# The burst of weighted values ahead of the burst of scores, and its copy ahead of the two row maxima, in a transformer of 22 stages

**Profiler page.** The page is one execution under the profiler, slowest core; times in us unless marked ns, Lnnn a source line. Parts: engine busy times, 40 slices in busy tenths (PEclk is TensorE's granted clock), DMA queues, the critical chain, the costliest instruction groups (busy, mean ns, idle before and its releaser), DMA issues.

```text
span 3211.0 us, 90706 instructions
## 1 busy us (share of the span) xinstructions
PE 3025.6 (94%) x29824; PEld 2681.5 (84%) x29824; DVE 2016.4 (63%) x5112; ACT 2290.3 (71%) x9240; POOL 1199.5 (37%) x1324
## 2 busy tenths in 40 slices
PE   6999998888889999999999999999899999899998
PEld 6888887777778888888888878888788888888888
DVE  5666666666666666666666656666566666666665
ACT  5777767767757777767777567777477777577775
POOL 2333354433433333443333333333233333333332
PEclk9999999999999999999999999999999999999999
DMA  3000000001000000000000000000000000000000
GB/s 101 0 3 2 0 1 11 0 1 34 17 18 1 20 8 0 24 8 1 20 8 16 8 9 9 18 1 17 15 1 20 8 0 21 10 1 1 2 0 14
DMA packets 39449, 36.11 MB, mean 11 GB/s; under 512 B 13008, under 2 KB 33744, under 8 KB 39088
## 3 DMA queue, kind: packets, MB, share of 16 engines
q1 hardware_dynamic: 39216, 33.14, 3.8%
HBM read 32.09 MB, written 1.05 MB: 10 GB/s over the span
## 4 chain that ended last, share of the span: by engine, by line
PE 70%; DVE 10%; issue 10%; ACT 7%; POOL 2%; DVEq 1%; DMA 0%; ACTq 0%; POOLq 0%; SPq 0%
PE score_ps L952 12%; PE o_ps L973 10%; PE y_ps L987 10%; PE pT_ps L961 10%; ACT probs L491 5%; PE o_ps L913 3%; PE y_ps L913 3%; PE o_ps L915 3%; PE o_ps L914 3%; PE qk_ps L913 3%; PE qk_ps L914 2%; PE qk_ps L915 2%; DVE negmax L715 2%; PE y_ps L915 2%; PE y_ps L914 2%
## 5 line engine op out<-in xcount | busy, mean ns | idle before, releaser
L491 ACT ACTIVATE probs<-score_ps,negmax 128x128 f32<-128x128 f32 (+1 forms) x3584 | 1271.5, 384 | 681.7 <-DVE negmax L715 653.2
L394 POOL TENSOR_TENSOR probs<-probs,rinv 128x480 f32<-128x480 f32 (+1 forms) x896 | 911.1, 1017 | 1768.4 <-DVE rinv L720 1768.3
L491 ACT ACTIVATION_READ_ACCUMULATOR probs<-score_ps,negmax 128x1 f32 x3584 | 811.2, 226 | 0.0
L715 DVE TENSOR_REDUCE negmax<-score_ps 128x4 f32<-128x480 f32 (+1 forms) x896 | 560.0, 666 | 67.7 <-PE score_ps L952 39.3
L961 PE MATMUL pT_ps<-ident,probs 128*128 128x128 f32 (+1 forms) x3584 | 540.1, 278 | 36.8 <-POOL probs L394 35.5
L952 PE MATMUL score_ps<-qkT 64*128 64x120 f32 (+3 forms) x7168 | 520.7, 284 | 48.5 <-DVE qkT L724 26.1
L952 PEld LDWEIGHTS score_ps<-qkT 64*128 64x128 f32 (+1 forms) x7168 | 437.3, 187 | 141.1 <-issue 85.1
L497 ACT ACTIVATE pT<-pT_ps 120x512 f32<-120x512 f32 (+1 forms) x896 | 534.9, 621 | 11.9 <-PE pT_ps L961 11.6
L961 PEld LDWEIGHTS pT_ps<-ident,probs 128*128 128x128 f32 (+1 forms) x3584 | 402.8, 139 | 121.9 <-POOL probs L394 51.3
L973 PE MATMUL o_ps<-pT,v_sb 120*64 120x128 f32 (+3 forms) x7168 | 489.5, 279 | 5.9 <-ACT pT L497 5.5
L724 DVE TENSOR_SCALAR qkT<-o_ps 128x512 f32<-128x512 f32 (+1 forms) x416 | 282.7, 680 | 281.6 <-PE o_ps L915 281.5
(11 more groups left out here) (97 smaller groups left out, 4524.2 us busy)
## 6 DMA issues: line engine op xcount, KB each, us to landing
w_raw<-L_xattn_w_qkv SPq DMA_DIRECT2D x12, 512.0 KB, 4.4
w_raw<-L_xattn_w_kv SPq DMA_DIRECT2D x8, 384.0 KB, 5.4
wo_sb<-L_xattn_w_sa_o SPq DMA_DIRECT2D x8, 256.0 KB
w_raw<-L_xattn_w_q SPq DMA_DIRECT2D x4, 512.0 KB, 3.5
wo_sb<-L_xattn_w_ca_o SPq DMA_DIRECT2D x8, 256.0 KB
obias<-out_biases SPq DMA_DIRECT2D x1, 1408.0 KB, 12.6
w_raw<-L_xattn_Wq SPq DMA_DIRECT2D x2, 512.0 KB, 4.9
wo_sb<-L_xattn_Wo SPq DMA_DIRECT2D x4, 256.0 KB
```

Source lines behind the costliest of these rows:

```text
L394: nc.gpsimd.tensor_tensor(p, p, r, ALU.mult).then_inc(probs_ready, 1)
L491: e = nc.scalar.activation(probs[:, q % 4, h, 0:keys], score_bank(q)[:, h, 0:keys], ACT.Exp, bias=negmax[:, q % 4, h:h + 1], accum_out=sum ...
L715: nc.vector.tensor_reduce(negmax[:, q % 4, :], score_bank(q)[:, :, 0:keys], AX.X, ALU.max, negate=True).then_inc(negmax_ready, 1)
```

**Starting point.**

| | before |
|---|---|
| median of 3 runs (lowest to highest) | 3214.65 us (3209.95 to 3219.56) |
| the profiled execution | 3212.94 us, span 3211.0 us |
| TensorE (PE) busy | 3025.6 us, 94% |
| ScalarE (ACT) busy | 2290.3 us, 71% |
| VectorE (DVE) busy | 2016.4 us, 63% |
| GpSimd (POOL) busy | 1199.5 us, 37% |
| mean granted TensorE clock | 0.993 |

**Task.**

```python
q = (x @ wq).reshape(B, S, N_HEADS, D_HEAD)
k = (xkv @ wk).reshape(B, T, N_HEADS, D_HEAD)
v = (xkv @ wv).reshape(B, T, N_HEADS, D_HEAD)
scale = D_HEAD ** (-0.5)
attn = jnp.einsum('bihd,bjhd->bhij', q, k) * scale
attn = jax.nn.softmax(attn, axis=-1)
out = jnp.einsum('bhij,bjhd->bihd', attn, v).reshape(B, S, D_ATTN)
return out @ wo + bo
```

**Modification.** Two orders are turned round in all four rounds of a group. On TensorE the burst that weighs the values (`weigh_values`) is issued before the burst of scores (`scores`), each with the waits that it had. On DVE the copy of the weighed values (`evacuate_out`) is issued before the two row maxima of the round's scores instead of after them. The last two rounds guard the scores with `on` (a group whose successor is an attention group); there the guard stays with the scores and the maxima. No instruction is added or taken away.

```diff
# DVE, rounds 1 to 4
+                    evacuate_out(a, n, 0)
                     row_max(Q + 4, 4, a.keys)
                     row_max(Q + 5, 5, a.keys)
-                    evacuate_out(a, n, 0)
                     inverse_sum(Q + 4, 4)
...
+                    evacuate_out(a, n + 1, 1)
                     row_max(Q + 6, 6, a.keys)
                     row_max(Q + 7, 7, a.keys)
-                    evacuate_out(a, n + 1, 1)
                     inverse_sum(Q + 6, 6)
...
+                    evacuate_out(a, n + 2, 2)
                     if on:
                         row_max(Q + 8, 8, b.keys)
                         row_max(Q + 9, 9, b.keys)
-                    evacuate_out(a, n + 2, 2)
...
-
+                    evacuate_out(a, n + 3, 3)
+                    if on:
                         row_max(Q + 10, 10, b.keys)
                         row_max(Q + 11, 11, b.keys)
-                    evacuate_out(a, n + 3, 3)
...
# TensorE, rounds 1 to 4
+                    weigh_values(a, n, 0, par, v_after, odd_after)
                     scores(a, n + 2, 2, par)
-                    weigh_values(a, n, 0, par, v_after, odd_after)
                     transpose_probs(Q + 2, 2, a.keys)
...
+                    weigh_values(a, n + 1, 2, par, v_after, odd_after + counts)
                     scores(a, n + 3, 3, par)
-                    weigh_values(a, n + 1, 2, par, v_after, odd_after + counts)
                     transpose_probs(Q + 4, 4, a.keys)
...
                     qk(5, 2)
 
+                    weigh_values(a, n + 2, 4, par, v_after, odd_after + (min(3 * counts, CH // 2)))
                     if on:
                         pe.wait_ge(even_qk_ready, odd_after + 2 * counts)
                         pe.wait_ge(odd_qk_ready, odd_after + 2 * counts)
                         scores(b, n + 4, 4, 1 - par)
-                    weigh_values(a, n + 2, 4, par, v_after, odd_after + (min(3 * counts, CH // 2)))
                     v(1, 1)
...
                     v(2, 1)
 
+                    weigh_values(a, n + 3, 6, par, v_after, odd_after + (CH // 2 if on else 0))
                     if on:
                         pe.wait_ge(even_qk_ready, odd_after + CH // 2)
                         pe.wait_ge(odd_qk_ready, odd_after + CH // 2)
                         scores(b, n + 5, 5, 1 - par)
-                    weigh_values(a, n + 3, 6, par, v_after, odd_after + (CH // 2 if on else 0))
                     v(3, 1)
```

**Outcome.** The kernel now needs 10.6% more time.

| | before | after |
|---|---|---|
| median of four runs (lowest to highest) | 3213.38 us (3209.95 to 3219.56) | 3554.17 us (3553.22 to 3555.06) |
| ratio | | 1.1058, 95% interval 1.1039 to 1.1077 |
| span of the profiled execution | 3211.0 us | 3553.3 us |
| mean granted TensorE clock | 0.993 | 0.981 |

The kernel became 10.6% slower, some 341 us; 3365 us were forecast. The first two rows are of the page after (busy shares; the chain that ended last). The other rows are TensorE's own waits after: who waited for whom, us in total, times, longest us.

What follows compares the result with a forecast made beforehand. The prediction took the kernel to be bound by TensorE's stream where the change acts, and summed 3215 + 90 (turn in the bank) + 70 (lag) - 10 (outT) = 3365 us, 8 in 10 between 3275 and 3440 us.

Steps and rivals of the forecast that it cites:

- The turn in the bank: Round three: values put first wait for DVE's copy of chunk five from o_ps; about 1.0 us a group, 90 us.
- The lag: Rounds four and one: scores, maxima and exponentials 1.1 us later make pT copies late; 0.8 us a group, 70 us.
- The number of groups: Groups whose successor has a fifth chunk: six pairs of full-width stages, 8 + 7 groups each, 90 groups.
- What is given back: TensorE's wait on the outT copy: the earlier copy takes back at most 25.6 us, counted as 10.
- the rival of the forecast: Wait on o_ps copy already paid elsewhere, outT wait disappears: about 3190 us; chance of faster 0.05.

**Why the direction was right and the size was not.**

The prediction was 3365 us, in a range of 3275 to 3440 us; the kernel takes 3554.17 us against 3213.38 us. It forecast slower, and rightly, but gave 150 us for what was 341 us.

**The main cause.** The kernel lost most of the 341 us because the row maxima, and with them the exponentials, come late in every round, and the copies that stand behind them on ScalarE and DVE keep TensorE waiting. Scores feed the longest chain of a round: row maxima on DVE, exponentials on ScalarE, reciprocals, division, transposes. Weighed values feed a short one, a copy. The change delays the long chain by one burst (1.1 us) in every round, and because ScalarE and DVE take their instructions in order, everything that stands behind the exponentials or behind the reciprocals is late with them. TensorE waits for it: a full-width group grew from 25.30 to 28.46 us on average. That a delay of the maxima alone suffices was shown by a kernel in which TensorE kept its old order and only DVE made the copy ahead of the maxima: 3628.88 us, slower than the whole change. With TensorE's order alone turned, the kernel took 3527.70 us.

The Trainium skill, page "TensorE: Matmul & The Clock Gate", section "Architectural detail: the array is 16× 32×32, not 1× 128×128", says that ScalarE's and VectorE's queues are strictly first in, first out. The trace agrees: a finished value chunk lay in PSUM at 1899.10 us and was copied only at 1900.31 us, when the exponentials ahead of it were through.

**The turn in the bank.** The forecast was that weighed values, moved ahead of the scores, wait about 1.0 us in round three until DVE has copied the fifth query-key chunk out of `o_ps`: 90 groups, 90 us. The mechanism was right. With round three alone turned, the values waited for that copy in exactly 90 groups, 75.0 us in all, 0.83 us each; the kernel was 124 us slower. In the full change this wait is longer, 1.30 us in a cross-attention group at 1889 us, because DVE makes that copy behind a reciprocal that itself waited for late exponentials. The forecast took the time of DVE's copy from the old trace, as though DVE would stay on time.

**The lag.** The forecast was that scores which end one burst (1.1 us) later make two copies of pT on ScalarE too late for TensorE, by about 0.3 us each, and likewise in round one: 0.8 us a group, 70 us. This is the step that failed. Even its own rows do not give 0.3 us for each: with 0.61 and 1.13 us to spare, a lag of 1.1 us is 0.5 us too much at one copy and nothing at the other. Above all, other copies on ScalarE behind the same exponentials were not looked at. The kernel before shows how little they had to spare, for the copy of the last value chunk and for that of the first query-key chunk:

```profile
1741.39 0.61 ACT L481 ACTIVATE v_sb<-y_ps 120x512 f32<-120x512 f32 x1
...
1742.14 2.02 PE L987 MATMUL y_ps<-wo_sb,outT 128*128 128x128 f32 x16
...
1748.40 0.61 ACT L476 ACTIVATE qkT<-qk_ps 128x496 f32<-128x496 f32 x1
...
1749.23 0.28 PE L913 MATMUL qk_ps<-h_lo,w_hi 128*128 128x256 f32 x1
```

The value copy ends at 1742.00, 0.14 us ahead of the matmuls that write its bank next, and the chunk's copy at 1749.01, 0.22 us ahead of the next use of its bank. In the kernel after, TensorE waited 80.7 us for the copy of the values, where it had not waited at all, and 59.1 us for that of the first query-key chunk, where it had waited 11.2 us. The waits for pT came to 105.9 us instead of 5.5, of which 47 us lie in the two stages with narrow heads. With rounds one, two and four turned and round three left as it was, the kernel took 3415.94 us: the lag, without the turn in the bank in round three, was worth 202 us, nearly three times the term.

**The number of groups.** The lag was counted in the 90 groups that have a fifth chunk. It needs no fifth chunk: in the two stages with narrow heads, which have none, a group went from 22.17 to 25.56 us on average, so that 16 groups, some 54 us, were left out.

**What is given back.** The forecast let the earlier copy to `outT` take back 10 of the 25.6 us for which TensorE waited on it. This wait went to nothing, so the term was too small; the rival of the forecast, in which the wait for the bank is already being paid elsewhere and this gain prevails (3190 us), was still far off, since about 353 us of waits were added.

**The rest of the 341 us.** TensorE's idle time accounts for 275 us of the span's 342, and its longer busy time for 67 us, a term that the forecast did not have. Some 25 of the 67 us lie in the two stages with narrow heads (272.9 us of busy time before, 298.0 us after, over 14 of their groups), where the clock fell at times, as shown below. Where the other 42 us come from was not separated. The new order of bursts by itself does not explain them: with DVE's order alone turned, TensorE's bursts stand as before and its busy time still rose by 99 us, 72 of them outside those two stages.

**What to carry to other kernels.**

When an order of bursts is turned, ask which burst feeds the longer chain on the other engines, and price the lag at every instruction that stands behind the delayed ones in those engines' lists, not only at those on the chain itself. Slack is to be read for each of them: here two copies had some 0.6 and 1.1 us to spare and were counted, and two others had some 0.1 and 0.2 us and were not. Putting those two copies, and one of pT with them, ahead of the exponentials on ScalarE gained 74 of the 341 us and shifted the waits, so orders on several engines have to be judged together: the same move was worth minus 74 us with values first and plus 96 us with scores first.

**What the runs showed of the hardware beyond that.**

In the narrow-head stages the clock fell behind some of the waits. In the kernel after, a group of the self-attention stage with narrow heads shows it:

```profile
645.67 1.10 PE L973 MATMUL o_ps<-pT,v_sb 128*32 128x128 f32 x16 [2.36 <-ACT pT L497]
646.70 2.08 PE L952 MATMUL score_ps<-qkT 32*128 32x128 f32 x16
```

The next rows give, for stretches of that group, the length, the busy time of each engine, and then the granted TensorE clock as a share of full speed, the DMA share and GB/s:

```profile
645.67:648.60 2.93, 2.93 (x32) 2.58 (x32) 0.87 (x2) 1.82 (x9) 1.34 (x2) 0.65 0.00 0
648.60:650.80 2.20, 2.20 (x12) 2.09 (x11) 1.29 (x2) 1.25 (x7) 0.00 (x0) 0.50 0.00 0
...
641.85:668.17 26.32, 22.61 (x210) 19.23 (x208) 16.15 (x39) 17.44 (x76) 10.22 (x13) 0.87 0.00 0
```

The burst of values at 645.67 had waited 2.36 us for a copy of pT. It still took 1.10 us; then, while the bursts behind it ran, the clock fell to 0.50, the level of 1.2 GHz, though TensorE was busy throughout, and the 16 score matmuls took 2.08 us where they take 1.16 at the level of 2.4 GHz. Over this group of 26.32 us the mean is 0.87; a group of the same stage in the kernel before shows 1.00:

```profile
629.33:651.68 22.35, 20.09 (x214) 16.71 (x212) 15.30 (x39) 17.59 (x76) 10.23 (x12) 1.00 0.01 2
```

The stop alone does not decide it. The group just ahead, in the kernel after, had the same stop of 2.36 us, and its clock stayed at 1.00:

```profile
616.77:641.85 25.08, 19.73 (x210) 16.42 (x208) 15.87 (x39) 17.44 (x76) 9.01 (x10) 1.00 0.00 0
...
620.59 1.07 PE L973 MATMUL o_ps<-pT,v_sb 128*32 128x128 f32 x16 [2.36 <-ACT pT L497]
```

The two groups differ by 1.2 us, an estimate of what the fall of the clock cost here; the other 2.7 us by which such a group is longer than before are waits. What makes the clock fall behind one stop and not behind the other, these runs do not show.

The Trainium skill, page "TensorE: Matmul & The Clock Gate", section "HAM oscillation — how this bites in real kernels", describes waits that throw the array back to its lower clock, so that the work behind them starts slow. The trace agrees in part: the low level came after a 2.36 us stop, but the first burst behind it ran at full speed, and another stop of that length had no such effect. With the waits of 1.30 us and less in the full-width group at 1889 us the clock stayed at 1.00.
